# Graph attention masks made in place by XOR-and-AND and a shift, with GpSimd's loop work on VectorE and four-bank PSUM copies

**Profiler page.** One profiled execution on the slowest core, in us unless ns is written; L12 is line 12 of the kernel. 1 busy time (PEld: TensorE's weight loads), 2 busy tenths in 40 slices (PEclk: granted clock), 3 DMA queues, 4 the chain that ended last, 5 costly groups with the idle time before them and its releaser, 6 DMA issues.

```text
span 3037.8 us, 100641 instructions
## 1 busy us (share of the span) xinstructions
PE 2708.4 (89%) x37132; PEld 2284.4 (75%) x37132; DVE 2732.1 (90%) x4153; ACT 2152.1 (71%) x2416; POOL 1131.4 (37%) x945
## 2 busy tenths in 40 slices
PE   7999996888888898889888888988898888999998
PEld 4555555888888888888888888888888888964443
DVE  6887779999999999999999999999999999976666
ACT  6666656878787787878787888878787788942222
POOL 2331005454354544444543545444445445110000
PEclk9999999999999999999999999999999999999999
DMA  7776651111112111111111121111111111155554
GB/s 213 203 186 166 144 133 46 39 30 28 30 28 43 29 29 29 29 40 32 30 28 30 29 43 29 29 29 29 44 28 30 28 30 34 27 145 158 147 152 131
DMA packets 327321, 205.63 MB, mean 68 GB/s; under 512 B 288528, under 2 KB 289040, under 8 KB 322960
## 3 DMA queue, kind: packets, MB, share of 16 engines
q1 hardware_dynamic: 306192, 127.21, 18.1%
q0 software_dynamic: 7040, 41.95, 6.8%
q10 hardware_dynamic: 13824, 33.56, 2.8%
HBM read 164.13 MB, written 55.31 MB: 72 GB/s over the span
## 4 chain that ended last, share of the span: by engine, by line
issue 33%; PE 29%; DVE 26%; ACT 8%; DVEq 2%; DMA 2%; ACTq 1%; POOL 0%; SPq 0%; POOLq 0%
PE ps L922 20%; DVE pos L725 8%; DVE cmp L701 8%; ACT cmp L506 7%; DVE neg L735 3%; DVE mix L755 3%; PE ps L856 2%; PE ps L858 2%; PE ps L857 2%; ACT mix L525 1%; PE ps L869 1%; DMA adj_in<-in_adj 1%; DMA a_row<-in_L_gnn_a 1%; DVE prod L612 1%; DVE s L615 1%
## 5 line engine op out<-in xcount | busy, mean ns | idle before, releaser
L506 ACT ACTIVATE cmp<-s1row,s 128x1024 int8<-128x1024 f32 x1536 | 1646.4, 1146 | 306.3 <-DVE pos L725 269.0
L922 PE MATMUL ps<-rhs,pos 128*128 128x130 f16 x16384 | 1226.4, 221 | 165.5 <-DVE mix L755 88.5
L922 PE MATMUL ps<-rhs,neg 128*128 128x130 f16 x16384 | 1227.1, 221 | 111.7 <-DVE neg L735 111.4
L922 PEld LDWEIGHTS ps<-rhs,pos 128*128 128x128 fp8e4 x16384 | 1005.9, 98 | 194.5 <-issue 186.1
L922 PEld LDWEIGHTS ps<-rhs,neg 128*128 128x128 fp8e4 x16384 | 1013.8, 98 | 136.7 <-issue 134.8
L725 DVE TENSOR_TENSOR pos<-adjT,cmp 128x1024 uint16<-128x1024 uint16 x1024 | 869.5, 853 | 22.0 <-ACT cmp L506 9.7
L735 DVE TENSOR_TENSOR neg<-adjT,pos 128x1024 uint16<-128x1024 uint16 x1024 | 785.6, 772 | 0.0
L701 DVE TENSOR_SCALAR cmp<-s1row,s 128x1024 uint8<-128x1024 f32 x512 | 472.6, 923 | 36.9 <-issue 36.9
L401 POOL TENSOR_TENSOR mix<-mix 128x512 f32<-128x512 f32 x64 | 70.1, 1095 | 647.9 <-DVE mix L755 647.9
L382 POOL TENSOR_TENSOR vbuf<-stage,vcol 128x512 f32<-128x512 f32 x120 | 288.6, 2405 | 9.4
L376 POOL TENSOR_TENSOR vcol<-col,ginv 128x16 f32<-128x16 f32 x60 | 83.8, 1397 | 458.1 <-DMA col<-col_d 458.0
(11 more groups left out here) (88 smaller groups left out, 2041.8 us busy)
## 6 DMA issues: line engine op xcount, KB each, us to landing
adj_in<-in_adj POOLq DMA_DIRECT2D x32, 1024.0 KB, 9.4
s1row<-s_d SPq DMA_DIRECT2D x63, 512.0 KB, 4.5
xin<-in_x SPq DMA_DIRECT2D x32, 512.0 KB, 9.1
seq_d<-seq_o ACTq DMA_DIRECT2D x64, 256.0 KB, 4.0
hid_d<-mix SPq DMA_DIRECT2D x128, 128.0 KB, 2.7
xres<-in_x SPq DMA_DIRECT2D x32, 512.0 KB, 5.0
out<-ybuf ACTq DMA_DIRECT2D x32, 512.0 KB, 5.1
stage<-seq_d SPq DMA_DIRECT2D x60, 256.0 KB, 4.4
```

The lines of the kernel that those rows point to most:

```text
L506: nc.scalar.activation(cmp[:, slot, jj, :].bitcast(I8), s1row[:, slot_row, :], ACT.Sign, scale=-1.0, bias=ns2[:, head, j:j + 1]).then_inc( ...
L922: return nc.tensor.matmul(ps[:, k, br * V2:(br + 1) * V2], m[:, sl, jj, k * P:(k + 1) * P].bitcast(F8), rhs[:, par, j, br, :], start=start ...
```

**Old kernel.**

- median of 3 timed runs: 3040.6 us (3039.51 to 3048.02)
- span of the profiled execution: 3037.8 us
- TensorE matmul busy: 2708.4 us (89%)
- TensorE weight load busy: 2284.4 us (75%)
- VectorE busy: 2732.1 us (90%)
- ScalarE busy: 2152.1 us (71%)
- GpSimd busy: 1131.4 us (37%)

**Task.**

```python
N, D_IN, H = 4096, 1024, 16; DH = 64
seq = (x @ W_seq).reshape(N, H, DH)
score1 = einsum('nhd,d->hn', seq, a1); score2 = einsum('nhd,d->hn', seq, a2)
scores = leaky_relu(score1[:, :, None] + score2[:, None, :], 0.2)
scores = scores + (1.0 - adj)[None] * -65500.0        # adj is 0/1, 4096 x 4096
attn = softmax(scores, axis=-1)
hidden = einsum('hij,jhd->ihd', attn, seq).reshape(N, D_IN)
return layernorm(x + elu(hidden @ W_out + b_out))
```

**Change tried.**

- `cmp`, `pos` and `neg` rings of four become a ring of eight `state` tiles and a ring of eight `neg` tiles. The comparison is written into `state`. The positive mask is made in place from it by one instruction over 32-bit words, `(state ^ 0x80808080) & adj`, and the edge byte is 192 instead of 64, so that the result is 0x40 (fp8 2.0), 0x80 (fp8 minus zero) or 0. The negative mask is made from `state` alone, `(state & 0x8080) >> 1`, over 16-bit words.
- ScalarE empties PSUM with two instructions of four banks (128x1040 elements each) without scaling. TensorE works on the first two and the last two pairs of a block four banks at a time.
- VectorE does what GpSimd did in the loop: `combine` in eight steps, which now also apply the row factors, and `chunk` in nine; a step or two stand after each pair of the next block. GpSimd keeps the first three chunks only.

```diff
-                                        cmp[:, q % CMP_SLOTS, :, :].bitcast(U16),
-                                        ALU.bitwise_and).then_inc(s.pos_made, 1)
+                both = state[:, q % RING, :, :].bitcast(U32)
+                nc.vector.scalar_tensor_tensor(out=both, in0=both, scalar=SIGN4, in1=adj_pair(part, q),
+                                               op0=ALU.bitwise_xor, op1=ALU.bitwise_and)\
+                    .then_inc(s.pos_made, 1)
...
-                nc.vector.tensor_tensor(neg[:, SLOT[q], :, :].bitcast(U16), adj_pair(part, q),
-                                        pos[:, SLOT[q], :, :].bitcast(U16),
-                                        ALU.bitwise_xor).then_inc(s.neg_made, 1)
+                nc.vector.tensor_scalar(neg[:, q % RING, :, :].bitcast(U16),
+                                        state[:, q % RING, :, :].bitcast(U16),
+                                        SIGN2, 1, ALU.bitwise_and, ALU.logical_shift_right)\
+                    .then_inc(s.neg_made, 1)
...
-                for k in range(BLK):
-                    act.wait_ge(s.bank_ready, BLK * g + k + 1)
-                    nc.scalar.activation(mix[:, k, :], ps[:, k, 0:V2], ACT.Copy,
-                                         scale=rowA[:, head, bass.ds(part * BLK + k, 1)])\
-                        .then_inc(s.mixA_made, 1)
+                for h in range(2):
+                    ks = slice(h * SIDE, (h + 1) * SIDE)
+                    act.wait_ge(s.bank_ready, 2 * g + h + 1)
+                    nc.scalar.activation(ev[:, ks, :, :].rearrange("p k b c -> p k (b c)"), ps[:, ks, 0:2 * V2],
+                                         ACT.Copy).then_inc(s.bank_free, 1)
...
+            def combine(step, g, head, part):            # on VectorE; step 0:
+                    nc.vector.tensor_tensor(hl[:, :, 0:V1], hl[:, :, 0:V1], hl[:, :, V1:V2], ALU.add)
+                                                          # 1040 elements; step 1, 1040:
+                    nc.vector.tensor_tensor(ev[:, :, :, 0:V1], ev[:, :, :, 0:V1], row2[...], ALU.mult)
+                                                          # 2: add the branches, 520; 3: reciprocal, 8;
+                                                          # 4: scale it, 8; 5: multiply, 512;
+                                                          # 6: copy to f16, 512; 7: subtract, 512
+            def chunk(step, c, head, part, par):          # on VectorE; 0: vcol, 16; then for each branch
+                                                          # multiply 512, copy 8, to f16 520, subtract 520
+            def whole_pairs(q0, h, par, start, stop):
+                for k in range(h * SIDE, (h + 1) * SIDE):
+                    for br, m in enumerate((state, neg)):
+                        for q in (q0, q0 + 1):
+                            for jj in range(2):
+                                last = mm(k, m, q % RING, jj, par, 2 * q + jj, br,
+                                          start and br == 0 and q == q0 and jj == 0,
+                                          stop and br == 1 and q > q0 and jj == 1)
+                return last
...
-                        for k in range(BLK):
-                            wait_alone(pe, "pe", s.bank_free, BLK * g + k + 1)
...
+                        for h in range(2):
+                            wait_alone(pe, "pe", s.bank_free, 2 * g + h + 1)
+                            last = whole_pairs(0, h, par, True, False)
```

More of the change, by code:

```diff
@@ L29 @@
 U16 = mybir.dt.uint16
+U32 = mybir.dt.uint32
 ALU = mybir.AluOpType
@@ L52, with released @@
 V_SCALE = 2.0 ** 15
-MASK_ONE = 64.0
+MASK_ONE = 192.0
+SIGN4, SIGN2 = 0x80808080, 0x8080
 AHEAD = 3
[L55 to L60, removed]
+RING = 8
+SIDE = BLK // 2
+def released(q):
+    return max(q, 1)
 RS = 9
@@ L94, in build @@
         adjT = sb("adjT", [P, NT, N], U8, ph13)
-        s1 = sb("s1", [P, H, NT], F32, ph13)
+        row2 = sb("row2", [P, 2, H, NT], F32, ph13)
+        s1 = row2[:, 0, :, :]
         s2 = sb("s2", [P, H, NT], F32, ph13)
@@ L141, in build @@
         prod0_at = seq0_at + NT * DH
-        vcol0_at = prod0_at + 2 * CT * V1
+        vcol0_at = prod0_at + CT * V1
         seq0 = spare[:, seq0_at:prod0_at].rearrange("p (t d) -> p t d", d=DH)
[L144 to L148, removed]
+        prod0 = spare[:, prod0_at:vcol0_at].rearrange("p (t c) -> p t c", c=V1)
+        vcol0 = spare[:, vcol0_at:vcol0_at + 2 * CT].rearrange("p (t b) -> p t b", b=2)
+        hid_part = [ev.rearrange("p t b c -> p t (b c)").bitcast(F16)[
+            :, :, 2 * V1 + i * DH:2 * V1 + (i + 1) * DH] for i in range(2)]
         w_raw = adjT[:, NT - KT:NT, :].bitcast(F32)
@@ L358, in _, with first_chunk @@
                 .then_inc(s.stat_reduced, 1)
-            nc.gpsimd.sem_inc(s.rhs_step, RS)
+            nc.gpsimd.sem_inc(s.rhs_made, 1)
             pool.wait_ge(s.exp_made, 1)
             pool.wait_ge(s.ginv_made, 1)
[L366 to L375, removed]
+            def first_chunk(c):
+                pool.wait_ge(seq0_loaded[c], DMA)
+                ts = slice(c * CT, (c + 1) * CT)
+                rows, cols = seq0[:, ts, :], colB[:, 0, ts, :]
+                at = RS * (c - 1)
@@ L391, in chunk @@
+                    pool.wait_ge(s.rhs_step, n + 3)
+                    nc.gpsimd.tensor_tensor(rhs[:, 0, ts, br, V1:V2], vbuf[:, :, :],
+                                            rhs[:, 0, ts, br, 0:V1], ALU.subtract)\
                         .then_inc(s.rhs_step, 1)
                     pool.wait_ge(s.rhs_step, n + 4)
+                nc.gpsimd.sem_inc(s.rhs_made, 1)
             for c in range(1, NB):
[L395 to L424, removed]
+                first_chunk(c)
             pool.wait_ge(s.hid_stored, 2 * G * DMA)
@@ L512, in pairs @@
                         act.wait_ge(s1row_loaded[slot_row], row_loads(g, slot_row))
-                    if not (isinstance(g, int) and g == 0 and q < CMP_SLOTS):
-                        wait_alone(act, "act", s.pos_made, NQ * g + q - CMP_SLOTS + 1)
-                    compare(slot_row, head, 2 * q, q % CMP_SLOTS, 0)
+                    if q >= RING:
+                        wait_alone(act, "act", s.neg_used, (NQ - 3) * g + released(q - RING))
+                    elif not (isinstance(g, int) and g == 0):
+                        was = q - RING + NQ
+                        if was < NQ - 2:
+                            wait_alone(act, "act", s.neg_used, (NQ - 3) * (g - 1) + released(was))
+                        else:
+                            wait_alone(act, "act", s.bank_ready, 2 * g)
@@ L539, in _ @@
+            act.wait_ge(s.ginv_made, 2)
+            pairs(0, 0, 0, [0, 1])
             act.wait_ge(s.s1_stored, DMA)
@@ L541, in _ @@
             act.wait_ge(s.expin_made, 4)
-            nc.scalar.activation(rowA[:, :, :], rowA[:, :, :], ACT.Exp).then_inc(s.exp_made, 1)
-            nc.scalar.activation(rowC[:, :, :], rowC[:, :, :], ACT.Exp).then_inc(s.exp_made, 1)
+            nc.scalar.activation(rowA, rowA, ACT.Exp).then_inc(s.exp_made, 1)
+            nc.scalar.activation(rowC, rowC, ACT.Exp).then_inc(s.exp_made, 1)
+            early, late = range(4), range(4, NQ)
             pairs(0, 0, 0, late)
             pairs(1, 0, 1, early)
-            act.wait_ge(s.exp_made, 3)
-            evacuate(0, 0, 0)
+            evacuate(0)
             with act.Fori(0, H - 1) as hd:
@@ L558, in _ @@
                     pairs(g + 1, H - 1, (g + 1) % 2, early)
-                evacuate(g, H - 1, g % NB)
+                evacuate(g)
             def output_tile(t, u):
@@ L676, in _ @@
             dve.wait_ge(s.ginv_made, 1)
-            nc.vector.tensor_tensor(vcol0, colB[:, :, 0, 0:CT], ginv[:, 0:1].unsqueeze(2).to_broadcast([P, 2, CT]),
-                                    ALU.mult).then_inc(s.first_step, 1)
-            nc.vector.tensor_copy(prod0[:, :, :, DH], colB[:, :, 0, 0:CT]).then_inc(s.first_step, 1)
-            dve.wait_ge(s.first_step, 2)
+            nc.vector.tensor_scalar(vcol0, colB[:, 0, 0:CT, :], ginv[:, 0:1], None, ALU.mult)\
+                .then_inc(s.first_step, 1)
+            dve.wait_ge(s.first_step, 1)
             dve.wait_ge(seq0_loaded[0], DMA)
             for br in range(2):
-                nc.vector.tensor_tensor(prod0[:, br, :, 0:DH], seq0[:, 0:CT, :],
-                                        vcol0[:, br, :].unsqueeze(2).to_broadcast([P, CT, DH]),
+                n = 1 + 3 * br
+                nc.vector.tensor_copy(prod0[:, :, DH], colB[:, 0, 0:CT, br]).then_inc(s.first_step, 1)
+                nc.vector.tensor_tensor(prod0[:, :, 0:DH], seq0[:, 0:CT, :],
+                                        vcol0[:, :, br:br + 1].to_broadcast([P, CT, DH]),
                                         ALU.mult).then_inc(s.first_step, 1)
+                dve.wait_ge(s.first_step, n + 2)
+                nc.vector.tensor_copy(rhs[:, 0, 0:CT, br, 0:V1], prod0[:, :, :]).then_inc(s.first_step, 1)
```

(207 more changed lines are left out.)

92 lines of the change are left out of this document (34 added, 58 removed).

**Predicted.** VectorE was taken to bound the block loop at 29.5 us, with TensorE and ScalarE near 29; coupling made it 30.6 per block. Against 34.27, 64 x 3.7 = 235 us saved gave 2805 us, range 2760 to 2900.

**After the run.** Slower: a run takes 8.6% more time than it did.

The changed kernel took 3306.36 us (3300.19 to 3307.13, 4 runs), against 3040.16 us before; the ratio is 1.0864, with a 95% interval of 1.0843 to 1.0885. It is 266 us slower, where 235 us of gain were forecast.

What follows compares the result with a forecast made beforehand.

Steps and rivals of the forecast that it cites:

- the chunk work: VectorE, block loop: the chunk steps taken over from GpSimd, priced at 3.5 us a block.
- The strongest way to no gain: Block loop: no faster one-source shift, 4 us more, and seventeen small steps stalling 0.1 us each; 35 us, about 3085 us.
- the negative mask: VectorE, block loop: sixteen masks from one 16-bit source, some 0.35 us each, 5.6 us a block.
- VectorE's work: Block loop: masks 9.8 and 5.6, compares 5.3, combine 4.7, chunk 3.5 us; 28.9 us a block.
- fetch waits: VectorE, block loop: about 0.6 us a block added to its instruction load, giving 29.5 us.
- The positive mask: VectorE, block loop: sixteen masks of 512 words, 0.61 us each after overlap, 9.8 us a block.
- ScalarE's four-bank copy: ScalarE, block loop: two PSUM copies of about 1.2 us each, beside 24 compares, 28.3 us a block.
- the slack for the coupling of three engines: Block loop: three engines of about 29 us each, not all absorbed by a ring of eight; 30.6 us expected.
- the PSUM hand-over: Block loop, ScalarE to TensorE: claimed to hide behind the other half's matmuls, with no time added.
- the block that was read: Kernel before, block loop: one block from row load to row load, 34.27 us, the base for 3.7 us saved.

**Why the prediction was wrong.**

The forecast was 2805 us, 235 us faster than before; the change made the kernel 266 us slower.

**The main cause, and the step that failed.** The prediction priced the chunk work that moved from GpSimd to VectorE by the durations of its instructions alone, 3.5 us a block, and left out the transfer that the first of them waits for. SyncE issues the load of the next `stage` and `col` only after VectorE has finished the hidden rows of the block and their stores are issued, and VectorE's very next step needs that load. GpSimd had stood at the same place for 7.9 us a block, and TensorE waited for it once in the whole run, 8.5 us. VectorE works in order and has all masks behind it, and its 59 waits came to 435.3 us. With SyncE's load issued before SyncE waits for those rows, and nothing else changed, the kernel took 2885.5 us instead of 3306.4: 421 us of difference. With the load put ahead of the stores and the row load, but still behind the finished rows, the wait halved, to 3.64 us a block, and the time was 3098.2 us, halfway. These two runs differ from the changed kernel in nothing but when the load starts, so the late load is the cause. With the chunk given back to GpSimd, the load as late as ever, it was 2818.8 us; that agrees, though this run also takes the chunk's 3.5 us of work off VectorE.

**How 435 us of waiting on VectorE became 421 us.** TensorE's waits for the negative masks were 435.6 us in the changed kernel and 131.6 us with the load ahead: 304 us. The other part is the clock. In one block, after 6.4 us without work, TensorE ran its next sixteen matmuls in 1.89 us instead of 1.07, at a granted clock of 0.56, mostly the lower level of 1.2 GHz. Summed over the loop its matmuls were 2577 us in the changed kernel and 2464 us with the load ahead: 113 us. Together they are 417 of the 421 us. The Trainium skill, in "TensorE: Matmul & The Clock Gate", section "HAM oscillation — how this bites in real kernels", describes such a loop, in which a recurring wait for a DMA sends the engine back to the low clock each time round, so that the wait is paid and then the slow restart; this trace agrees.

**The strongest way to no gain was the wrong one.** It had the negative mask without a faster mode and small stalls of 0.1 us between dependent steps, 3085 us. The mask took 421 ns (forecast about 0.43 with its overlap), and the small steps stall little: masks stand between most of them, no wait is shown there, and the one pair that stands back to back in each block, the reciprocal and its scaling, is 0.04 us apart in the timeline (0.19 us from 1400.87 us, then 1401.10). A wait for a transfer was not among the ways considered, although the kernel before showed it in its costliest rows: GpSimd's `vcol` step, 458.1 us idle behind `col`. It was harmless only on the engine that it was on.

**What was right.** VectorE's work was forecast at 28.9 us a block, without fetch waits. With the load ahead a block is 32.1 us long, and VectorE's waits for ScalarE's PSUM copies (97.4 us), for ScalarE's compares (76.0) and those with no releaser in the trace, which the forecast called fetch waits (32.6), are 206 us over 64 blocks, 3.2 each: that leaves 28.9 us of work. The positive mask was forecast at 0.61 us plus the overlap of 0.08 and took 0.689. ScalarE's four-bank copy was forecast at about 1.2 us and took 1.04. That the one-source 16-bit mask is much faster than the two-source one (0.42 against 0.68 us for 1024 elements) fits the Trainium skill, "VectorE: DVE Perf Modes", section "Rules for kernel authors": dense bf16 gives four times the rate on copy and scalar operations, twice on two tensors; the runs show the same order for integer bytes taken as 16-bit words, at a ratio of 1.6.

**What was mis-sized besides.** Even without the late load the block is 32.1 us, not the 30.6 forecast, and the kernel 2885.5, not 2805. The term is the slack for the coupling of three engines of about 29 us each. The prediction gave 1.1 us to it beyond VectorE's 29.5, and let the PSUM hand-over hide behind the other half's matmuls; measured, VectorE waits 2.7 us a block for ScalarE, 1.5 of them for the PSUM copies, while ScalarE in turn has 219.8 us of idle time ahead of these copies, 3.4 a block, waiting for TensorE. The traces show this ring of waits; which link would have to give to win the 80 us was not tried. A smaller error went the other way: the block that was read, 34.27 us, is shorter than the mean one of the kernel before, 34.67 (GpSimd's first chunk step goes from 506.1 to 2551.7 us over 59 blocks), which makes 26 us over 64 blocks.

**What the rest of the change is worth.** Masks, four-bank hand-over and GpSimd's release together make the kernel 5.2% faster than before (ratio 0.9482, 0.9466 to 0.9498) once the load comes in time. With the chunk left on GpSimd and the load as late as ever, the rest makes it 7.3% faster (0.9267, 0.9247 to 0.9287). The single shares were not taken apart, and the kernel before was not run with its load moved.

**What to carry to other kernels.**

When work moves from one engine to another, its waits move too. So before pricing the instructions look at the idle time ahead of each in the profile of the old engine: a large wait that costs nothing there can be paid in full on an engine that works in order and feeds the critical path, as here. Then follow the transfer back to what its issuing queue waits for first; here a load that needed only a free buffer stood behind a store that needed the block's last result, and exchanging the two was worth 421 us of 3306.

**What the runs showed of the hardware.**

- VectorE's wait of 7.4 us a block cost TensorE 304 us in idle time and 113 us in slow matmuls: over a quarter of the 421 us was the lower clock after the gaps and not the gaps. In the kernel with the load ahead, where the usual gap is shorter (131.6 us in 83 waits, against 435.6 us in 135), the matmuls had their mean of 221 ns.
- GpSimd's work lengthens VectorE's instructions beside it, but not always. With the chunk on GpSimd the positive masks went from 689 to 783 ns and the negative ones from 421 to 532 ns. Counted in the trace of that run from 500 to 2350 us, positive masks that lay mostly beside GpSimd's instructions had a mean of 1.11 us (227 of them), those beside none 0.68 (702). The compares (float in, bytes out) stayed at 748 ns, though 102 of them lay beside GpSimd's instructions too (0.75 us, against 0.74). In the kernel before compares were lengthened: 1.06 us for the 245 that lay mostly beside GpSimd's work, 0.74 for those beside none, 923 ns over all. What makes this difference between the two kernels is open. The Trainium skill, "SBUF — State Buffer", section "SBUF: two separate sides", says that VectorE, in a two-port mode or with two inputs in SBUF, and GpSimd share one pair of ports under an exclusive lock, and that the loser blocks for the whole instruction. The masks agree: with GpSimd at work a single negative mask took up to 1.36 us in the timeline, beside 0.42 us without. The compares in this run show little of it.
- The load of `col`, 8 KB, took 4.2 us from issue to landing in the changed kernel, as long as the 256 KB of `stage` issued 0.6 us ahead of it (4.3). There the 512 KB row load was issued 0.7 us ahead of `stage`. In the two kernels in which the row load does not come right ahead of them, `col` took 2.5 us and `stage` 2.7 and 2.8. The likely reading is that the small load pays for the large one issued just ahead of it; no run moved the row load alone. The Trainium skill, "DMA: Bandwidth & Descriptors", section "Anatomy of one DMA — SWDGE (gpsimd) path", puts about 2 us of fixed cost on each transfer, most of it completion. That figure is for transfers that GpSimd issues; these are SyncE's, and the measured 2.5 and 4.2 us decide here.
